# Routers, the ternary layer and the Mamba gates rewritten in an eight-layer network

**Profile.** How to read it: one execution, slowest core, us unless ns; L and a number is a source line. 1 busy time by engine, 2 the same in 40 slices (tenths; PEclk the granted TensorE clock), 3 DMA queues, 4 the chain that set the end, 5 groups by cost and what they waited for, 6 DMA issues and landing times. The chain is left out here.

```text
span 3069.2 us, 47277 instructions
## 1 busy us (share of the span) xinstructions
PE 2227.3 (73%) x15098; PEld 1531.8 (50%) x15098; DVE 1896.1 (62%) x5160; ACT 1299.1 (42%) x2754; POOL 1156.5 (38%) x1207
## 2 busy tenths in 40 slices
PE   2899999999986872293788975668888888640380
PEld 0566666666675661172355545545555555430270
DVE  3677777777767663014567647858888888553016
ACT  2354544545432450031245542267777777200130
POOL 2342424333311014452211111167777777404451
PEclk9899999999996685596689887779999999755695
DMA  7300000000020000122323230000000000000122
GB/s 212 106 1 0 0 0 0 0 0 0 0 62 0 0 0 24 53 71 73 83 62 82 72 93 0 0 0 1 0 0 0 0 0 0 0 0 30 53 65 73
DMA packets 105856, 93.76 MB, mean 31 GB/s; under 512 B 12268, under 2 KB 92294, under 8 KB 105606
## 3 DMA queue, kind: packets, MB, share of 16 engines
q1 hardware_dynamic: 98086, 76.85, 9.0%
q0 software_dynamic: 7680, 15.81, 1.6%
HBM read 62.15 MB, written 46.26 MB: 35 GB/s over the span
## 5 line engine op out<-in xcount | busy, mean ns | idle before, releaser
L2860 POOL TENSOR_SCALAR mb_w<-mb_duT,mb_bT 128x256 f32<-128x256 f32 x512 | 465.2, 928 | 144.3 <-PE bank L2870 133.4
L38 POOL TENSOR_TENSOR scrap<-ones 128x1 f32<-128x1 f32 x96 | 20.0, 208 | 806.3 <-DVE gla_ss L420 486.9
L2796 DVE TENSOR_TENSOR_SCAN mb_hs<-mb_dA,bank 128x512 f32<-128x512 f32 x256 | 300.6, 1203 | 31.5 <-issue 24.8
L2889 PE MATMUL bank<-mb_hc,ident 128*128 128x512 f32 x512 | 252.3, 616 | 24.6 <-DVE mb_hc L2806 23.4
L2140 DVE TENSOR_REDUCE ra_mx<-bank 128x2 f32<-128x512 f32 x256 | 166.3, 686 | 95.9 <-PE bank L2017 94.3
L2851 ACT ACTIVATE mb_dA<-mb_delta,mb_A 128x255 f32<-128x255 f32 x512 | 217.7, 495 | 4.7 <-DVE mb_hs L2796 4.5
L2226 ACT ACTIVATE ra_pT<-bank 128x512 f32<-128x512 f32 x256 | 139.4, 596 | 128.5 <-PE bank L2037 127.5
L1791 ACT ACTIVATE e_hid<-bank,e_b 128x512 f32<-128x512 f32 (+1 forms) x128 | 81.2, 634 | 237.9 <-PE bank L1810 235.0
L2870 PE MATMUL bank<-ident,mb_w 128*128 128x128 f32 x1024 | 150.1, 280 | 35.7 <-DVE mb_hs L2796 26.3
L1802 PE MATMUL bank<-ident,e_x 128*128 128x128 f32 x112 | 18.8, 292 | 199.3 <-DMA e_x<-queue 199.3
L1774 POOL DMA_INDIRECT results<-e_y,e_x x112 | 107.5, 960 | 147.6 <-DVE e_y L1845 122.6
(11 more groups left out here) (523 smaller groups left out, 6229.4 us busy)
## 6 DMA issues: line engine op xcount, KB each, us to landing
results<-const_empty SPq DMA_DIRECT2D x2, 4096.0 KB
e_got<-results SPq DMA_DIRECT2D x32, 256.0 KB, 3.4
rope_rows<-ra_part SPq DMA_DIRECT2D x48, 128.0 KB, 1.9
ra_k<-rope_rows SPq DMA_DIRECT2D x32, 192.0 KB, 3.2
ra_q<-rope_rows SPq DMA_DIRECT2D x32, 192.0 KB, 4.0
queue<-const_spare_rows SPq DMA_DIRECT2D x1, 4128.0 KB
e_x<-queue SPq DMA_DIRECT2D x8, 516.0 KB
e_w<-in_L_ffn_w SPq DMA_DIRECT2D x2, 2048.0 KB, 8.1
```

The lines of the kernel that those rows point to most:

```text
L2796: dve.tensor_tensor_scan(hs[n // 2 % 2][:, n % 2, :, :].rearrange("p c t -> p (c t)"), dA[n % RD][:, :, :].rearrange("p c t -> p (c t)"), ...
L2860: ins = pool.tensor_scalar(w[n % RH][:, h, :], duT[k][:, h, :], bT[k][:, h, n:n + 1], None, ALU.mult)
L2889: ins = pe.matmul(YB[:, :], g.ident[:, :], hc[grp % 2][:, j, :, :].rearrange("p c t -> p (c t)"), start=(n == 0), stop=(n == NS - 1))
```

**Old kernel.**

| what | us |
|---|---|
| kernel, median of 3 runs | 3078.66 |
| profiled execution, its own time | 3071.34 |
| its span | 3069.2 |
| router 1: from its first instruction to the first logits' input (norm) | 1130.14 to 1136.04 |
| router 1: two sequences, start of L961 to start of L961 | 1144.81 to 1149.32 |
| ternary layer: first instruction, then start of its first tokens | 1836.71, 1865.80 |
| Mamba: one sequence, L2703 to L2703 | 2317.60 to 2356.24 |
| Mamba: last instruction of VectorE | 2650.52 |
| router 3: first instruction | 2655.37 |
| router 3: last slots computed | 2798.34 |

**Task.**

```python
# router, L1_ffn (no bias, places in order) and L3_ffn (bias, places by weight)
logits = xt @ wg                      # 4096 x 128 @ 128 x 8, L3: + router_b
scores = softmax(logits); gates_k, idx_k = top_k(scores, 2)
gates_k = gates_k / gates_k.sum(-1, keepdims=True)
# place in the expert's queue by a cumulative sum, then the rows go to the queue

# L2_ffn, ternary layer
h = layer_norm(x, ln1_g, ln1_b)
h = gelu(h @ ternary_quant(w1).T + b1)          # 128 -> 512
h = layer_norm(h, ln2_g, ln2_b)
out = h @ ternary_quant(w2).T + b2              # 512 -> 128

# L3_attn, Mamba: u and res are the halves of xn @ W_in + b_in
u = silu(conv(u))
dt, Bm, Cm = split(u @ W_x)
delta = softplus(dt @ W_dt + b_dt)
y = selective_scan(u, delta, A, Bm, Cm, D)      # 256 channels x 16 states
out = (y * silu(res)) @ W_out + b_out
```

**Patch.** Routers: ScalarE makes the normalised rows directly in the rows that are sent to the queues (`row_of(0, tile)`), GpSimd copies them for the second choice, TensorE transposes from there. All logits stay in one bank, and the bias is added once to all of them. The power for the norm is taken in two parts, 4 tiles and 28. The 16 sequences are unrolled, and the two cumulative sums have banks of their own.

```diff
-            norm.vector(dve)
+            dve.tensor_scalar(var[:, :], moments[:, :, 1], LN_EPS, None, ALU.add).then_inc(var_ready, 1)
-            def logits(i):
-                for u in U:
-                    if not isinstance(i, int):
-                        wait_apart(dve, g, kept0[u], i)
-                        dve.wait_ge(kept1[u], i)
-                    normalised(dve, g, xn[u], i * 2 + u, g.rs).then_inc(xn_ready[u], 1)
-                for u in U:
-                    dve.wait_ge(lg_psum[u], i + 1)
-                    dve.tensor_copy(lg[:, ds(i * (4 * E_N) + u * 2 * E_N, 2 * E_N)], L[u][:, 0:2 * E_N])\
-                        .then_inc(lg_ready[u], 1)
+            for part, tiles in enumerate(parts):
+                dve.wait_ge(rs_ready, part + 1)
+                dve.scalar_tensor_tensor(out=nmr[:, tiles], in0=moments[:, tiles, 0], scalar=-1.0, in1=g.rs[:, tiles],
+                                         op0=ALU.mult, op1=ALU.mult).then_inc(nmr_ready, 1)
...
+            for tiles in parts:
+                pool.tensor_tensor(g.rs[:, tiles], var[:, tiles], g.neg_half[:, tiles], ALU.pow).then_inc(rs_ready, 1)
+            for s in range(NSEQ):
+                pool.wait_ge(kept0, s + 1)
+                for h in range(2):
+                    ins = pool.tensor_copy(row_of(1, 2 * s + h), row_of(0, 2 * s + h))
+                ins.then_inc(kept1, 1)
...
+            def normalised_rows(s):
+                if s == 0 or s == 2:
+                    act.wait_ge(nmr_ready, 1 + s // 2)
+                for h in range(2):
+                    tile = 2 * s + h
+                    ins = act.activation(row_of(0, tile), g.x[:, tile * P:(tile + 1) * P], ACT.Identity,
+                                         bias=nmr[:, tile:tile + 1], scale=g.rs[:, tile:tile + 1])
+                ins.then_inc(kept0, 1)
...
+            for s in range(NSEQ):
+                act.wait_ge(xT_psum, s + 1)
+                if s >= 2:
+                    act.wait_ge(lg_psum, s - 1)
+                act.activation(xT[s % 2][:, :], T[s % 2][:, 0:256], ACT.Copy).then_inc(xT_ready, 1)
+                if s + 2 < NSEQ:
+                    normalised_rows(s + 2)
...
+            if bias is not None:
+                pe.matmul(g.pb[3][:, 0:E_N], g.ones[0:1, :], bias[:, :], start=True, stop=True).then_inc(bias_psum, 1)
+            turned(0)
+            for s in range(NSEQ):
+                if s + 1 < NSEQ:
+                    turned(s + 1)
+                pe.wait_ge(xT_ready, s + 1)
+                for h in range(2):
+                    ins = pe.matmul(L[:, (2 * s + h) * E_N:(2 * s + h + 1) * E_N], xT[s % 2][:, h * P:(h + 1) * P],
+                                    w[:, :], start=True, stop=True)
+                ins.then_inc(lg_psum, 1)
...
-                if k:
-                    pe.wait_ge(cum_ready, 1)
```

```diff
-                    dve.tensor_tensor(a2[u][:, :, :], a[u][:, :, :], a[u][:, :, :], ALU.mult).then_inc(sq_ready[u], 1)
-                    dve.tensor_reduce(a2s[u][:, :], a2[u][:, :, :].rearrange("p c t -> p t c"), AXX, ALU.add)\
-                        .then_inc(a2_ready[u], 1)
+        act.activation(a2[u][:, :, :], a[u][:, :, :], ACT.Square).then_inc(sq_ready, 1)
...
+    def pool_sums(pool, s, u):
+        pool.wait_ge(sq_ready, s + 1)
+        pool.tensor_tensor(a2[u][:, 0:2, :], a2[u][:, 0:2, :], a2[u][:, 2:4, :], ALU.add).then_inc(half_ready, 1)
+        pool.wait_ge(half_ready, s + 1)
+        if over(s, 2):
+            pool.wait_ge(o_psum, s - 1)
+        pool.tensor_tensor(a2s[u][:, :], a2[u][:, 0, :], a2[u][:, 1, :], ALU.add).then_inc(a2_ready, 1)
...
+    def pe_step(pe, s, u, on=True, far=True):
+        w = 1 - u
+        if on:
+            pe_hidden(pe, s + 1, w)
+        if far:
+            pe_tokens(pe, s + 2, u)
+        pe_output(pe, s, u)
+        pe_squares(pe, s, u)
+
+    def act_step(act, s, u, on=True, far=True, farther=True):
+        w = 1 - u
+        if on:
+            act_hidden(act, s + 1, w)
+        if far:
+            act_tokens(act, s + 2, u)
+        if on:
+            act_squares(act, s + 1, w)
+        if farther:
+            act_normalised(act, s + 3, w)
+
+    def dve_step(dve, s, u):
+        dve_moments(dve, s, u)
+        dve_centred(dve, s, u)
+        dve_scaled(dve, s, u)
+        dve_result(dve, s, u)
+        dve_stats(dve, s, u)
+        dve_keep(dve, s, u)
+
+    def pool_step(pool, s, u):
+        pool_sums(pool, s + 1, 1 - u)
+        pool_power(pool, s, u)
```

```diff
-                ins = act.activation(cv[:, c, :], UB[:, c * 256:(c + 1) * 256], ACT.Identity, bias=conv_all[:, c:c + 1])
+                ins = act.activation(cv[:, c, :], UB[:, c * 256:(c + 1) * 256], ACT.Identity, bias=half_b[:, c:c + 1],
+                                     scale=0.5)
...
-            act.activation(e1[:, :, :], cv[:, :, :], ACT.Exp, scale=-1.0).then_inc(e_ready, 1)
-        if stage == 3:
-            act.wait_ge(e_ready, s + 1)
-            act.activation(e1[:, :, :], e1[:, :, :], ACT.Ln, bias=1.0).then_inc(e1_ready, 1)
-            if not first(s):
-                act_gate_log(act, s - 1)
-            act.wait_ge(e1_ready, s + 1)
-            act.activation(e1[:, :, :], e1[:, :, :], ACT.Exp, scale=-1.0).then_inc(rc_ready, 1)
-            if not first(s):
-                act_gate_exp(act, s - 1)
+            act.activation(e1[:, :, :], cv[:, :, :], ACT.Tanh).then_inc(rc_ready, 1)
...
-            dve.tensor_tensor(uc[k][:, :, :], cv[:, :, :], e1[:, :, :], ALU.mult).then_inc(uc_ready, 1)
+            dve.scalar_tensor_tensor(out=uc[k][:, :, :], in0=e1[:, :, :], scalar=1.0, in1=cv[:, :, :],
+                                     op0=ALU.add, op1=ALU.mult).then_inc(uc_ready, 1)
...
-            act.activation(e2[:, :, :], rs[:, :, :], ACT.Exp, scale=-1.0).then_inc(er_ready, 1)
+            act.activation(e2[:, :, :], rs[:, :, :], ACT.Tanh).then_inc(er_ready, 1)
...
-    ACT_WHEN = {1: (0,), 3: (1, 2), 4: (3,), 7: (4,), 8: (5,), 9: (6,), 11: (8, 9)}
+    ACT_WHEN = {1: (0,), 3: (1, 2), 7: (4,), 8: (5,), 9: (6,), 11: (8, 9)}
```

More of the change, by code:

```diff
@@ L1455, in router @@
     U = range(2)
-    norm = Norm(g, sb, sig)
-    xn = [sb(f"xn{u}", [P, 2, P]) for u in U]
+    var, nmr, bias_p = sb("var", [P, NTILE]), sb("nmr", [P, NTILE]), sb("bias", [P, E_N])
     xT = [sb(f"xT{u}", [P, SEQ]) for u in U]
@@ L1524, in step @@
                 dve.wait_ge(done, n[0])
-            for u in U:
-                dve.wait_ge(lg_ready[u], NSEQ // 2)
-            lg3 = lg[:, :].rearrange("p (t e) -> p t e", e=E_N)
+            dve.wait_ge(lg_psum, NSEQ)
+            if bias is not None:
+                dve.wait_ge(bias_ready, 1)
+                dve.tensor_tensor(lg[:, :].rearrange("p (t e) -> p t e", e=E_N), lg3, per_expert(bias_p[:, :]), ALU.add)\
+                    .then_inc(bias_ready, 1)
+                dve.wait_ge(bias_ready, 2)
+                lg3 = lg[:, :].rearrange("p (t e) -> p t e", e=E_N)
             pr, oh1, oh2, tmp, val, hit, over, even = a3
@@ L1643, in _ @@
                         queued(j, (oh1, oh2)[j], (w1, w2)[j], tmp[:, :, :], place)
-                dve.tensor_copy(small[3][:, :], small[1][:, :]).then_inc(cum_ready, 1)
         @block.gpsimd
         def _(pool):
[L1648 to L1657, removed]
+            pool.wait_ge(var_ready, 1)
+            for tiles in parts:
[5 more added lines that the diff above has]
+                ins.then_inc(kept1, 1)
+            pool.wait_ge(kept1, NSEQ)
             for k in range(2):
@@ L1667, in _ @@
         def _(act):
[L1668 to L1677, removed]
+            def normalised_rows(s):
[6 more added lines that the diff above has]
+                ins.then_inc(kept0, 1)
+            normalised_rows(0)
+            normalised_rows(1)
+            for s in range(NSEQ):
[5 more added lines that the diff above has]
+                    normalised_rows(s + 2)
             act.wait_ge(done, 2)
@@ L1682, in _, with turned @@
         def _(pe):
[L1683 to L1696, removed]
+            def turned(s):
+                pe.wait_ge(kept0, s + 1)
+                if s >= 2:
+                    pe.wait_ge(xT_ready, s - 1)
+                for h in range(2):
+                    ins = pe.transpose(T[s % 2][:, h * P:(h + 1) * P], row_of(0, 2 * s + h), g.ident[:, :])
+                ins.then_inc(xT_psum, 1)
+            if bias is not None:
+                pe.matmul(g.pb[3][:, 0:E_N], g.ones[0:1, :], bias[:, :], start=True, stop=True).then_inc(bias_psum, 1)
[4 more added lines that the diff above has]
+                pe.wait_ge(xT_ready, s + 1)
+                for h in range(2):
+                    ins = pe.matmul(L[:, (2 * s + h) * E_N:(2 * s + h + 1) * E_N], xT[s % 2][:, h * P:(h + 1) * P],
+                                    w[:, :], start=True, stop=True)
+                ins.then_inc(lg_psum, 1)
             if by_weight:
@@ L2357, in ternary_mlp @@
     unit = sb("unit", [P, 2])
-    wr = sb("wr", [P, HID])
```

(193 more changed lines are left out.)

228 lines of the change are left out of this document (104 added, 124 removed).

**Effect.** Faster: a run takes 4.2% less time than it did.

The changed kernel takes 2951.02 us, median of 4 runs (2945.46 to 2955.22), against 3078.97 us (3078.53 to 3080.64) before: ratio 0.9581, 95% interval [0.9566, 0.9597]. The profiled execution took 2951.07 us with a span of 2949.2 us, 120.0 us shorter than the span before. The profiled execution before took 3071.34 us, 7 us less than the shortest of its four timed runs, which is why the two spans differ by less than the medians (128.0 us).

The account below looks back on a forecast made before the run. No engine was taken to bound the whole kernel: layers follow one another, so their savings add. Mamba 40, ternary 28 and 12, router 3 33 and router 1 15 sum to 128 us, giving 2950 us, range 2912 to 2990.

Parts of the forecast that it names:

- Ternary layer, forecast 40 us: Ternary layer: squares to ScalarE and sums to GpSimd save 28 us, earlier weights' preparation 12 us more.
- 5.2 us for a sequence in place of 7.1: Ternary layer's loop: with squares and sums off VectorE, a sequence takes 5.2 us in place of 7.1, 28 us.
- The weights' preparation: Ternary layer: it no longer stands behind two powers of 5.4 us each, 12 us more saved.
- Router 3, forecast 33 us: Router of layer 3: unrolled, 55 us become 28; with the split power and one wait gone, together 33 us.
- router 1, forecast 15: Router of layer 1, without bias: 36 us become 27; with the norm and the sums 15 us.
- TensorE's work for a sequence: Router 3, unrolled: only TensorE's transposes and logits remain, 1.7 us a sequence.
- The power paid for 4 columns only: Router 3's norm: the power of 32 columns, 5.5 us, is paid for 4 columns.
- The bias: Router 3's old loop: the bias is added by as much TensorE work as the logits.
- Mamba, forecast 40 us: Mamba layer: of VectorE's 54.1 us wait for the gate in 16 sequences, 2.5 us each comes back, 40 us.
- The busy times: Mamba layer: in a sequence of 38.6 us VectorE has work for 34.3, TensorE for about as much.
- The rival that Tanh needs a table of its own: Mamba: two or three more loads of 1.28 us per sequence stall the decays; kernel ends at 3090 us; slower given 0.02.
- a ternary pipeline in lockstep at 9 us a sequence: Same rival, ternary layer: the single-buffered pipeline runs in lockstep at 9 us a sequence; 3090 us; slower given 0.02.

**Why the prediction was right, and where its terms were off.**

The time was forecast at 2950 us and measured at 2951 us. That the total is right to 1 us is luck: the terms have errors of both signs, from -15 to +5 us. Their sum was 128 us, and the four layers gave 16.6 + 45.1 + 24.8 + 37.2 = 123.7 us in the profile. The main cause of the outcome was forecast rightly: nothing overlaps the layers, and in each of the four a serial piece was taken away. In the ternary layer it is VectorE's squares and sums (33 of its 45 us), in router 3 the bias (18 of its 37 us) and a round trip through four engines, which router 1 had too, in Mamba VectorE's wait for the gate (2.74 us a sequence). With only the routers changed the kernel took 3025.9 us, with only the ternary layer 3040.5 us, with only the Mamba gates 3059.1 us, against 3082.2 us, and each changed layer's length was the same to 1 us as with all three together.

- **Ternary layer, forecast 40 us, measured 45.** The mechanism was right: VectorE set the pace. With squares and sums put back on VectorE and the rest of the change kept, the layer grew by 33 us. What was forecast as 5.2 us for a sequence in place of 7.1 measured 4.76, with TensorE now busy 37.03 of 40 us and granted the full clock (1.00, 0.86 before). (The forecast's 28 us for this should have been 30 by its own 1.9 us for 16 sequences.) From its first hidden matmul on the layer took 31 us less, and not 16 times 2.3, so filling and draining the longer pipeline took some 6 us back (my estimate). The weights' preparation was put at 12 us and the first hidden matmul came 14.3 us earlier.
- **Router 3, forecast 33 us, measured 37; router 1, forecast 15, measured 16.6.** Two terms were off and offset each other. TensorE's work for a sequence was put at 1.7 us and took 1.17 (1.17 too in router 1). The power paid for 4 columns only, with one wait between the sums, was to save some 6 us in each router. The wait and the steps around it gave 1.9 us in router 3. The split of the power gave no more than what two sequences of 1.17 us do while its second part runs, as the third sequence needs the other 28 columns: ScalarE waited for them until 6.4 us after the first instruction, where the tokens of the old kernel started after 5.9 us. The bias was rightly seen as a price: put back for every tile it made the router's logits 18 us later (and the router 21.2 us longer; the other 3.1 us stand in a search whose code is the same, and stay unexplained). That the rest of the gain is the unrolling is read from the rows, not shown by a run of its own.
- **Mamba, forecast 40 us, measured 24.8: the step that was mis-sized.** The forecast took 2.5 us for each sequence out of a wait of 54.1 us in 16, as the chain to the gated input would be about 5 us shorter and part of the wait would not come back. That wait was 12.94 us once, where the layer fills, and 2.74 us in each of the fifteen other sequences, so that 2.5 us was nearly all there was to take. The reason was right: with four activations and two table loads put back on ScalarE behind the Tanh, where only its load counts and not the chain, the layer took 638 us, within the 637.5 to 642.2 us of this Mamba code without them, and a sequence took 37.07 us, 0.3 us more than one at full clock without them. The size was not. The wait of 2.74 us for the gate became 0.87 us for TensorE's out-projection, which still reads the buffer to be written: 1.87 us, 38.64 to 36.77 us a sequence. Then, in ten of the fifteen intervals, TensorE's clock fell for some 3 us in every sequence, four matmuls took 3.24 in place of 1.98 us, VectorE waited 0.7 us for decays, and the interval was 37.56 us: 0.8 us lost again, 8 us in the layer. Without the falls the layer would have given some 33 us (24.8 + 8, my estimate). In all eight profiles, from the third of the fifteen intervals on, those that are some 0.8 us longer are exactly those whose mean granted clock is 0.95 or 0.96 in place of 1.00, but no run forced the clock, so that it makes the wait is read from the rows, not shown by an experiment.
- **The busy times** that the Mamba forecast gave for a sequence, 34.3 us of VectorE and about as much of TensorE, do not come out of the window that it names (19.59 and 21.44 of 25 us, that is 30 and 33 of 38.6 us). Over 520 us of the layer VectorE was busy 446.50 and TensorE 463.11 us, 33.2 and 34.4 us a sequence.
- **The rival that Tanh needs a table of its own** beside Exp fell: in the changed kernel 500 us of the Mamba layer have table loads only at the Ln of delta and at the decay behind it. The Trainium skill, "ScalarE: Activation LUTs", section "Table sets: the hidden batching unit", lists tanh in the set of exp; the trace agrees, with no load at either Tanh and 1283 ns for each load that is left. Its other half, a ternary pipeline in lockstep at 9 us a sequence, fell too, with 4.76 us.
- **The range** of 2912 to 2990 us had to cover what no term held: the rotary attention, untouched, took 381.4 us in the profile before and 388.7 us after, and between 389.1 and 395.6 us in the six other kernels. The profiled execution before took 3071.3 us, its timed runs 3078.5 to 3080.6, so that its attention was probably 7 us shorter than in those (an estimate; there is one trace of it).

**What to carry to other kernels.**

Cut both spans at the layers before judging a total: one that is right to 1 us held terms that were 15 us off, and an untouched layer moved by as much as 14 us. When a wait on the slowest engine goes away, look for what stands second at the same instruction, here the reader of the buffer to be written, since that bounds the gain and not the length of the chain that was cut. A norm taken in two parts helps only for as long as the first part feeds the pipeline; here it fed two sequences of 1.17 us against 4.8 us for the second part.

**What the hardware showed that was not expected.**

Two of VectorE's tiny operations were stretched while GpSimd summed: in the ternary layer a product of 128x2 with both inputs in SBUF took 631 ns on the mean and a copy of 128x4 within SBUF 549 ns, against 160 and 171 ns with the sums on VectorE. That is 16 times 0.85 us, some 14 us of VectorE's time, hidden here as TensorE sets the pace. The scalar-tensor-tensor that reads PSUM next to them kept its 159 ns, and the aggregation of statistics, with one input in SBUF, its 163 ns. The Trainium skill, "SBUF — State Buffer", section "SBUF: two separate sides", says that GpSimd and a VectorE operation with two SBUF inputs, or in a two-port mode, hold one shared pair of ports in turn; these rows agree in which operations were hit and which not.

TensorE's clock fell from 2.4 GHz to the 1.2 GHz level (granted 0.50) for some 3 us behind an idle time of 1.74 us in ten Mamba sequences, and did not fall behind the same idle time in others of the same execution. With the same Mamba code the fall came in 6 or 7 of fifteen intervals in three other kernels, and, from the third interval on, in one in each of the three with the old gates. With 65 us more work on ScalarE in 500 us it came in none, and there the idle time before the same matmuls was 1.33 us. What decides it is open.
